# x of the first six steps set on the diagonal from one transfer, and an opening in another order

### What is the reference?

```python
h = tok(x, W, bias, ln1_g, ln1_b, ln2_g, ln2_b)   # layernorm of 16x16 patches, matmul 768 -> 256, layernorm
h = concatenate([h, txt], axis=1)                  # 196 image tokens + 77 text tokens
# attn, on every second token of _layernorm(h), rms-normed and projected to x_proj and gate:
def step(h, xt):
    h = tanh(h * A + xt[:, :, None] * Bm)
    return h, h @ c_sum + Dv * xt
h_last, ys = scan(step, h0, swapaxes(x_proj, 0, 1))
out = (swapaxes(ys, 0, 1) * silu(gate)) @ w_out.T + b_out      # repeated for the two tokens of a step
h = h + out
h = h + ffn(_layernorm(h))                         # silu(gate) * up, hidden 768, integer weights
```

### What does the change do?

One transfer (`load_row`, issued by ScalarE) brings x of the first six steps as plain rows; for these steps VectorE (steps 0, 1, 3; a bitwise and with a mask) and GpSimd (steps 2, 4, 5; a product with a 0/1 table) write the diagonal form to `x_first`, which lies in the output buffer. All 16 diagonal loads of group 0 are issued by SP and awaited from step 6 on. The opening has another order: spread rows ahead of the sums of W, 10 warming matmuls in place of 18 and none in two later places, raw loads of the odd halves, b_out and w_out issued later and by ScalarE, and the raw statistics of the odd tokens of group 0 inside the scan.

```diff
-T_COLS = 23
+T_LANE = 23
+T_COLS = T_LANE + 16
+
+
+FIRST = 6
+FIRST_DVE, FIRST_POOL = (0, 1, 3), (2, 4, 5)
...
-    ("tok_affine", "pool", 0, 1, (507,)), ("raw_stats", "dve", 1, 2, (5, 7)), ("raw_stats", "dve", 1, 5, (9,)), ("raw_rstd", "pool", 1, 1, (102,)),
-    ("tok_in", "dve", 1, 3, (13, 15, 21)), ("tok_rstd", "pool", 1, 1, (255,)), ("tok_norm", "pool", 1, 1, (277,)),
-    ("tok_affine", "pool", 1, 1, (291,)), ("xa_turn", "pe", 1, 0, (6,)), ("xaT", "act", 1, 0, (9,)), ("proj", "pe", 1, 0, (12, 14, 16, 18)),
+    ("tok_affine", "pool", 0, 1, (507,)), ("raw_stats", "dve", 0, 2, (7, 9)), ("raw_stats", "dve", 0, 5, (10,)), ("raw_rstd", "pool", 0, 1, (112,)),
+    ("raw_stats", "dve", 1, 2, (11, 13)), ("raw_stats", "dve", 1, 5, (14,)), ("raw_rstd", "pool", 1, 1, (152,)),
+    ("tok_in", "dve", 1, 3, (17, 25, 27)), ("tok_rstd", "pool", 1, 1, (287,)), ("tok_norm", "pool", 1, 1, (301,)),
+    ("tok_affine", "pool", 1, 1, (315,)), ("xa_turn", "pe", 1, 0, (6,)), ("xaT", "act", 1, 0, (9,)), ("proj", "pe", 1, 0, (12, 14, 16, 18)),
...
-WARM_START, WARM_LOAD, WARM_NORM, WARM_SPREAD = 18, 6, 22, 6
+WARM_START, WARM_NORM, WARM_SPREAD = 10, 22, 0
...
+        x_first = outs[:, :, :, :].rearrange("p n u d -> p (n u d)").bitcast(FP16).rearrange("p (t k) -> p t k", t=FIRST)
+        col = excess[:, 0:D]
...
+        def load_row(eng):
+
+            eng.wait_ge(parts_wr[0], 16)
+            by_row = scan_scr[0].rearrange("(c l) d u x t -> (l d u x) c t", l=CHUNK)
+            eng.dma_start(x_row[:, :, :], by_row[:, :, 0:FIRST * B]).then_inc(row_ld, 16)
...
+        def first_of(t):
+            return x_first[:, t, :], x_row[:, :, :].rearrange("p c t -> p (c t)")
+
+        def set_first_vector(dve, t):
+
+            dve.wait_ge(s_lane, 16)
+            dve.wait_ge(row_ld, 16)
+            to, row = (v.bitcast(INT32).rearrange("p (c w) -> p c w", c=CHUNKS) for v in first_of(t))
+            shape = [128, CHUNKS, CHUNK, B // 2]
+            dve.tensor_tensor(to.rearrange("p c (l w) -> p c l w", l=CHUNK),
+                              row[:, :, t * B // 2:(t + 1) * B // 2].unsqueeze(2).to_broadcast(shape),
+                              lane[:, :].unsqueeze(1).unsqueeze(3).to_broadcast(shape), ALU.bitwise_and).then_inc(first_dve, 1)
+
+        def set_first_pool(gp, t):
+
+            gp.wait_ge(s_tab, 16)
+            gp.wait_ge(row_ld, 16)
+            to, row = (v.rearrange("p (c w) -> p c w", c=CHUNKS) for v in first_of(t))
+            shape = [128, CHUNKS, CHUNK, B]
+            gp.tensor_tensor(to.rearrange("p c (l b) -> p c l b", l=CHUNK),
+                             row[:, :, t * B:(t + 1) * B].unsqueeze(2).to_broadcast(shape),
+                             tab[:, T_LANE:T_LANE + CHUNK].unsqueeze(1).unsqueeze(3).to_broadcast(shape), ALU.mult).then_inc(first_pool, 1)
...
-            dve.wait_ge(s_colsum, 1)
-            dve.scalar_tensor_tensor(tok_c[0:e, :], POSTS[0:e, 0:D], raw_minus[0:e, 0:1], tok_bias[0:e, :], ALU.mult, ALU.add).then_inc(s_shift, 1)
+            if g == 0:
+                dve.wait_ge(s_colsum, 1)
+            else:
+                dve.wait_ge(s_col, 1)
+            dve.scalar_tensor_tensor(tok_c[0:e, :], (POSTS[0:e, 0:D], col[0:e, :])[g], raw_minus[0:e, 0:1], tok_bias[0:e, :], ALU.mult, ALU.add).then_inc(s_shift, 1)
...
-            clear_second(sc, 0, 1)
+            clear_second(sc, 0, 2)
             sc.wait_ge(s_rows_ps, 1)
             sc.activation(rows[:, 1:3, :].rearrange("e a d -> e (a d)"), PRE[0:EVEN, 0:2 * D], ACT.Copy).then_inc(s_rows, 1)
+            clear_second(sc, 2, 3)
             sc.dma_start(ident[:, :], unit).then_inc(s_ident, 16)
-            sc.dma_start(bias_r[:, :], b_out.to_broadcast([BIAS_ROWS, D])).then_inc(s_bout, 16)
-            clear_second(sc, 1, 2)
             sc.wait_ge(s_sums_ps, 1)
             sc.activation(sums[:, :], EMB[0:2, 0:D], ACT.Copy).then_inc(s_sums, 1)
             sc.wait_ge(s_bias, 1)
             sc.activation(tok_bias[:, :], Y[0:EVEN, 0:D], ACT.Copy).then_inc(s_row, 1)
-            clear_second(sc, 2, CLEARS_ACT)
+            clear_second(sc, 3, CLEARS_ACT)
             sc.wait_ge(s_tab, 16)
             sc.wait_ge(s_win, 16)
             for j in range(DB):
                 sc.activation(in_w[:, j, :], in_w[:, j, :], ACT.Copy, scale=tab[:, T_NORM + j:T_NORM + j + 1]).then_inc(s_in, 1)
+            sc.dma_start(lane[:, :], lanes).then_inc(s_lane, 16)
+            for g in range(2):
+                load_half_raw(sc, g, 1)
+            sc.dma_start(bias_r[:, :], b_out.to_broadcast([BIAS_ROWS, D])).then_inc(s_bout, 16)
+            sc.dma_start(out_w[:, :, :], w_out).then_inc(s_wout, 16)
...
-            if n == PARTS * GROUP_AT[g]:
+            if n == PARTS * max(GROUP_AT[g], FIRST):
                 pe.wait_ge(diag_ld[g % 2], 16 * CHUNK * (g // 2 + 1))
+            if t in FIRST_DVE and p == 0:
+                pe.wait_ge(first_dve, FIRST_DVE.index(t) + 1)
+            if t in FIRST_POOL and p == 0:
+                pe.wait_ge(first_pool, FIRST_POOL.index(t) + 1)
             pe.wait_ge(grown, n + 1)
             for k in range(PART_CHUNKS):
                 c = p * PART_CHUNKS + k
-                mm = pe.matmul(U[p][:, k * CHUNK * B:(k + 1) * CHUNK * B], b_st[:, c, :], x_diag[g % 2][:, c, :, tb:tb + B],
+                if t < FIRST:
+                    x_t = x_first[:, t, c * CHUNK * B:(c + 1) * CHUNK * B]
+                else:
+                    x_t = x_diag[g % 2][:, c, :, tb:tb + B]
+                mm = pe.matmul(U[p][:, k * CHUNK * B:(k + 1) * CHUNK * B], b_st[:, c, :], x_t,
                                start=False, stop=True, skip_group_check=True)
...
-                        pe.wait_ge(s_shift, FIRST_NORMS)
+                        pe.wait_ge(s_shift, 1)
+                        pe.wait_ge(s_col, 1)
...
+                load_half(sp, 0, 1)
                 load_half_raw(sp, 1, 0)
-                load_half(sp, 0, 1)
                 load_half(sp, 1, 1)
-                load_half_raw(sp, 0, 1)
-                load_half_raw(sp, 1, 1)
-                sp.dma_start(out_w[:, :, :], w_out).then_inc(s_wout, 16)
                 write_parts(sp, 0)
-                set_diagonal(sp, 0, 0, CHUNK // 2)
+                set_diagonal(sp, 0, 0, CHUNK)
...
                     vector_stage(dve, "raw_stats", 1, k)
+                dve.tensor_copy(col[:, :], POSTS[:, 0:D]).then_inc(s_col, 1)
+                for n in range(PARTS):
+                    grow(dve, n)
                 for k in range(3):
                     vector_stage(dve, "tok_in", 1, k)
+                for t in FIRST_DVE[0:2]:
+                    set_first_vector(dve, t)
                 centre_first(dve, 1)
-                vector_stage(dve, "raw_stats", 0, 2)
+                for n in range(PARTS, 2 * PARTS):
+                    grow(dve, n)
                 norm_first(dve, 1)
                 for k in range(2):
                     vector_stage(dve, "ln_stats", 1, k)
-                for n in range(PARTS):
+                for n in range(2 * PARTS, 3 * PARTS):
                     grow(dve, n)
-                for k in (3, 5):
-                    vector_stage(dve, "raw_stats", 0, k)
-                for n in range(PARTS, 2 * PARTS):
-                    grow(dve, n)
+                set_first_vector(dve, FIRST_DVE[2])
                 xa_first(dve, 1)
-                for n in range(2 * PARTS, TOTAL):
+                for n in range(3 * PARTS, TOTAL):
...
-                set_diagonal(sc, 0, CHUNK // 2, CHUNK)
+                load_row(sc)
...
-                pool_stage(gp, "raw_rstd", 0, 1)
+                set_first_pool(gp, FIRST_POOL[0])
                 pool_stage(gp, "ln_rstd", 1, 0)
+                for t in FIRST_POOL[1:]:
+                    set_first_pool(gp, t)
...
                 keep_warm(pe, UP, WARM_START)
-                weight_sums(pe, 0)
                 spread_rows(pe)
-                keep_warm(pe, UP, WARM_LOAD)
                 for n in range(W_PIECES):
-                    if n >= 1:
-                        weight_sums(pe, n)
+                    weight_sums(pe, n)
```

More of the change, by code:

```diff
@@ L97 @@
     ("tok_in", "dve", 0, 3, (37, 39, 39)), ("tok_rstd", "pool", 0, 1, (425,)), ("tok_norm", "pool", 0, 1, (487,)),
-    ("tok_affine", "pool", 0, 1, (507,)), ("raw_stats", "dve", 1, 2, (5, 7)), ("raw_stats", "dve", 1, 5, (9,)), ("raw_rstd", "pool", 1, 1, (102,)),
-    ("tok_in", "dve", 1, 3, (13, 15, 21)), ("tok_rstd", "pool", 1, 1, (255,)), ("tok_norm", "pool", 1, 1, (277,)),
-    ("tok_affine", "pool", 1, 1, (291,)), ("xa_turn", "pe", 1, 0, (6,)), ("xaT", "act", 1, 0, (9,)), ("proj", "pe", 1, 0, (12, 14, 16, 18)),
+    ("tok_affine", "pool", 0, 1, (507,)), ("raw_stats", "dve", 0, 2, (7, 9)), ("raw_stats", "dve", 0, 5, (10,)), ("raw_rstd", "pool", 0, 1, (112,)),
+    ("raw_stats", "dve", 1, 2, (11, 13)), ("raw_stats", "dve", 1, 5, (14,)), ("raw_rstd", "pool", 1, 1, (152,)),
```

(15 more changed lines are left out.)

### What does the profiler show before the change?

The page is one execution under the profiler, slowest core; times in us unless marked ns, Lnnn a source line. Parts: engine busy times, 40 slices in busy tenths (PEclk is TensorE's granted clock), DMA queues, the critical chain, the costliest instruction groups (busy, mean ns, idle before and its releaser), DMA issues.

```text
span 235.7 us, 7400 instructions; the slowest of 8 cores (234.3 to 235.7 us)
## 1 busy us (share of the span) xinstructions
PE 216.6 (92%) x2974; PEld 145.3 (62%) x2974; DVE 171.7 (73%) x461; ACT 149.5 (63%) x405; POOL 95.8 (41%) x192
## 2 busy tenths in 40 slices
PE   8998859998989898899998999999999999999992
PEld 4467636654556454567754687557775666656791
DVE  7448777868977888666788767987678678775642
ACT  5365235688898998565776757766657766665230
POOL 6022358173655344702437612184307242264440
PEclk9999985999999999999999999999999999999999
DMA  6984269952100120000020001110000200000102
GB/s 154 250 230 129 54 145 301 263 170 38 54 3 4 39 34 0 3 3 0 26 44 10 4 3 35 28 38 3 3 0 28 43 17 21 21 0 3 36 3 60
DMA packets 12081, 13.55 MB, mean 57 GB/s; under 512 B 7621, under 2 KB 9096, under 8 KB 12045
## 3 DMA queue, kind: packets, MB, share of 16 engines
q1 hardware_dynamic: 10585, 10.38, 17.7%
q0 software_dynamic: 432, 2.36, 3.5%
q10 hardware_dynamic: 1028, 0.31, 0.8%
HBM read 10.80 MB, written 2.24 MB: 55 GB/s over the span
## 4 chain that ended last, share of the span: by engine, by line
PE 64%; DVE 18%; ACT 9%; issue 5%; POOL 3%; DVEq 0%
PE U L1128 17%; PE Y L1143 12%; DVE U L652 9%; ACT h L906 5%; PE PRE L1216 4%; PE EMB L1191 4%; PE UP L1270 3%; PE POSTS L1298 3%; PE POSTS L1299 3%; PE GATE L1270 3%; ACT excess L916 3%; PE EMB L1235 2%; PE UP L1078 2%; PE UP L1271 2%; PE GATE L1271 2%
## 5 line engine op out<-in xcount | busy, mean ns | idle before, releaser
L652 DVE TENSOR_TENSOR U<-h,U 128x256 f32<-128x256 f32 x274 | 114.7, 426 | 40.3 <-ACT h L906 36.9
L906 ACT ACTIVATE h<-U 128x256 f32<-128x256 f32 x274 | 104.5, 383 | 55.0 <-PE U L1128 49.9
L1128 PE MATMUL U<-x_diag,b_st 128*128 128x64 f16 x1096 | 83.2, 200 | 11.5 <-DVE U L652 7.4
L1128 PEld LDWEIGHTS U<-x_diag,b_st 128*128 128x128 f16 x1096 | 58.3, 99 | 49.0 <-DVE U L652 38.9
L1143 PE MATMUL Y<-h,read_st 128*32 128x128 f32 x1096 | 59.3, 289 | 0.1
L1143 PEld LDWEIGHTS Y<-h,read_st 128*32 128x32 f32 x1096 | 21.7, 109 | 8.6 <-ACT h L906 0.4
L1068 POOL CAST act_h<-act 128x400 f16<-128x400 f32 (+3 forms) x15 | 7.6, 507 | 23.1 <-DVE act L838 23.1
L1191 PE MATMUL EMB<-w_st,x_in 128*100 128x256 f32 (+1 forms) x48 | 15.6, 408 | 0.0
L1298 PE MATMUL POSTS<-down_w,act_h 128*100 128x256 bf16 (+3 forms) x60 | 15.3, 280 | 0.0
L1299 PE MATMUL POSTS<-down_w,act_l 128*100 128x256 bf16 (+3 forms) x60 | 15.0, 275 | 0.0
L1270 PE MATMUL UP<-fx_h,up_w 128*128 128x200 f16 (+3 forms) x60 | 14.8, 254 | 0.2 <-DVE act L838 0.2
(11 more groups left out here) (185 smaller groups left out, 332.5 us busy)
## 6 DMA issues: line engine op xcount, KB each, us to landing
w_st<-W SPq DMA_DIRECT2D x2, 384.0 KB, 5.6
gate_w<-w_gate POOLq DMA_DIRECT2D x1, 768.0 KB, 11.8
up_w<-w_up POOLq DMA_DIRECT2D x1, 768.0 KB, 15.4
down_w<-w_down POOLq DMA_DIRECT2D x1, 768.0 KB, 16.6
x_in<-xT SPq DMA_DIRECT2D x1, 624.0 KB, 12.4
raw<-xtok SPq DMA_DIRECT2D x1, 624.0 KB
x_in<-xT SPq DMA_DIRECT2D x2, 300.0 KB, 10.6
raw<-xtok SPq DMA_DIRECT2D x2, 300.0 KB
```

The costliest lines, as they stand in the source:

```text
L652: dve.tensor_tensor(U[p][:, 0:PART].rearrange("p (l b) -> p l b", b=B), h[:, before % RING, cols_of(p)].rearrange("p (l b) -> p l b", b=B) ...
L906: sc.activation(h[:, t % RING, cols_of(p)], U[p][:, 0:PART], ACT.Tanh, scale=1.0 / U_SCALE).then_inc(squashed, 1)
L1128: mm = pe.matmul(U[p][:, k * CHUNK * B:(k + 1) * CHUNK * B], b_st[:, c, :], x_diag[g % 2][:, c, :, tb:tb + B], start=False, stop=True, ski ...
```

### How fast was the old version?

| What | Before |
|---|---|
| Time, median of 3 | 237.7 us |
| The profiled execution's own time | 237.54 us |
| Its span, slowest core | 235.7 us |
| PE busy | 216.6 us (92%) |
| DVE busy | 171.7 us (73%) |
| ACT busy | 149.5 us (63%) |
| POOL busy | 95.8 us (41%) |
| Mean granted clock of the cores | 0.985 to 0.996 |
| First matmul of the scan | 31.61 us |

### What was predicted before the run?

Bound by a chain of latencies where the change acts: TensorE's opening, VectorE's token norms, then the transfer of x. Terms -0.5 - 0.7 + 0.4 + 0.2, about -0.6 us, gave 237.1 us, range 235.8 to 238.8.

### Did it help?

Change in run time: +5.2%.

The changed kernel takes 250.11 us (median of 4 runs, 249.54 to 250.62) against 237.69 us before: ratio 1.0521, 95% interval 1.0495 to 1.0546. It is 12.4 us slower; the forecast was 237.1 us.

What follows compares the result with a forecast made beforehand.

Steps and rivals of the forecast that it cites:

- these statistics, with one set of x, at +0.4 us: First scan steps: three raw statistics of 0.56 us and one set of x move between the growths, giving back 0.4 us.
- The opening, forecast at -0.5 us: Before the first embedding: six warming matmuls of 0.83 us go; transfers of W and x may catch part, so -0.5 us.
- its strongest way to slower: Opening: with 10 warming matmuls TensorE idles and stays slow, all gain lost, about 239 us; slower overall had chance 0.23.
- From x to the first matmul, forecast at -0.7 us: First step: some 2.5 us of issuing off, 1.3 us for pieces and 0.5 us for setting x added, net -0.7 us.
- The 1.3 us for the row's small pieces: First step, transfer of x: an estimated 1.3 us added for its 1024 pieces of 48 bytes going out at once.
- The sets of x in diagonal form, forecast at 0.5 us each on VectorE and 1.3 us on GpSimd: First steps: 0.5 us for the vector operation setting x; GpSimd's three sets 1.3 us each, from 0.67 for half the columns.
- The step by which the order lets GpSimd's sets finish in time: First steps: the order lets GpSimd's three sets of 1.3 us each finish before the steps that need them.
- The lower clock before the scan, forecast at 0 to +0.5 us: Before the first step: warming gone, clock already 0.50 from 35 to 40 us, a like fall expected, 0 to +0.5 us.

### Why was the prediction wrong?

**Main cause.** The scan runs in slots, two to a step, and the tokens come in groups that share two buffers. The raw load of group 2 overwrites the buffer of group 0, and so waits for three statistics of group 0 that the change moved into slots 7 to 10 of the scan. It was issued at 43.07 us instead of 31.58, landed 13.5 us later beside the feed-forward weights, and stopped VectorE and the scan for 6.3 us in slot 19. With the three statistics put back ahead of the scan, and nothing else, the stop was gone and the kernel took 243.18 us instead of 250.11. The prediction put these statistics, with one set of x, at +0.4 us of VectorE time. It priced them as work on VectorE and never asked who waits for them: they free the buffer of group 2, and SP issues in order behind that wait. This is the step that failed most.

**The opening, forecast at -0.5 us.** The prediction took off the removed warming matmuls. Measured, x_parts came 2.4 us later (26.14 against 23.74 us). Six embedding matmuls took 2.76 us at 1.2 GHz instead of 1.46 us at 2.4 GHz, after fewer warming matmuls and an idle stretch of 1.65 us, with one-row matmuls ahead of the sums. So the step that took 0.5 us off for the removed matmuls missed in sign. With 18 warming matmuls alone half of the cores were fast early and the time did not move (250.55 us); with number and order both as before it fell to 247.59 us. The prediction had named too few warming matmuls as its strongest way to slower, not the order, and put the whole at some 2 us over its forecast, to 239 us. The Trainium skill, TensorE: Matmul & The Clock Gate, section "What's actually happening", says that the low clock is the default and that activity releases it. The trace agrees as far as it goes: the same six matmuls at two speeds, the slow one after less work and an idle stretch.

**From x to the first matmul, forecast at -0.7 us.** This step, one transfer of x in place of waiting for all 16, was right in direction. On the two profiled cores the size agrees too: 7.87 us before (31.61 - 23.74) and 7.15 us now (33.29 - 26.14). That is luck of the cores. Over all eight the mean fell from 8.2 us (7.6 to 8.9) to 6.6 (6.0 to 7.4), so this stretch is 1.6 us shorter, over twice the forecast. The 1.3 us for the row's small pieces had no row behind it; on the profiled cores the row landed 3.3 us after its issue had ended, where the last diagonal load had landed after 2.1.

**The sets of x in diagonal form, forecast at 0.5 us each on VectorE and 1.3 us on GpSimd.** Alone they take 0.42 us and 1.07 to 1.29 us, so the prices were right and the concurrency was not. The step by which the order lets GpSimd's sets finish in time, at no cost to VectorE, failed: where GpSimd was at work on a set, VectorE's set took 1.27 and 2.82 us. With all six on VectorE each took 0.42 us and the kernel 248.60 us, 1.5 us less.

**The lower clock before the scan, forecast at 0 to +0.5 us.** The prediction expected a fall like the one before the change, and it was longer. The profiled core had 0.50 in the whole window from 40 to 45 us, where the kernel before had 0.91, and a second fall after the stop, with 0.50 from 55 to 60 us. No run separates its cost from the waits that bring it about.

**The sum.** Undone one at a time the statistics are worth 6.9 us, the opening 2.5 and the sets 1.5; together 8.9 (241.21 us), less than the 10.9 that these add up to. With the second half of the 16 diagonal loads issued by ScalarE again as well it is 241.27 us, against 237.97 for the kernel before beside it. That leaves 3.3 us, and there the trace of the slowest core shows GpSimd waiting for the diagonal loads of group 0 until 37.32 us (its load of gate_w, which comes behind that wait, went out at 33.61 before) and VectorE waiting 2.57 us for GpSimd. In that trace the row's pieces hold ScalarE's queue until 28.9 us, and the diagonal loads behind them move until 35.95 us, beside the loads of group 2, of which the raw one went out at 29.83 us instead of 31.44; of VectorE's wait, 0.9 us is GpSimd's `raw_rstd` of group 0, which the change moved into the slots. No run separates these, nor the later slots of group 1's work, so what the last 3.3 us are made of stays open. The forecast did not have the loads behind the row at all.

### What carries over to other kernels?

An operation that reads a buffer is also the gate of the next load into it. Before moving it later, follow the buffer to its next load, and that load to its first reader; the price is not the operation's own time. Put work on VectorE and GpSimd at the same time only after checking in a trace that one does not hold up the other: here 0.42 us became 1.27 and 2.82. Where a kernel's time is that of the slowest of several cores, look at every core's opening: with 18 warming matmuls alone four of eight cores were cured, and the time did not move. And compare a step over all cores: one pair of them gave 0.7 us for a gain of 1.6.

### What did the runs show of the hardware?

- In one and the same program SP issued faster on some cores than on others. In the changed kernel the 16 diagonal loads take SP 5.53 to 5.54 us on cores 0, 2, 4 and 6 and 7.40 to 7.41 us on cores 1, 3, 5 and 7. I had expected one figure. The timelines of cores 0 and 1:

```profile
27.78 5.53 SPq L598 DMA_DIRECT2D x_diag<-scan_scr  x16
```

```profile
27.74 7.41 SPq L598 DMA_DIRECT2D x_diag<-scan_scr  x16
```

- A VectorE operation that was kept out by GpSimd did not get in between GpSimd operations that follow each other: begun at 36.92 us, it took 2.82 us and ended about 0.3 us after the second of two sets of 1.07 us each, and it took 2.82 to 2.83 us on all eight cores.
- With one and the same program (the changed kernel with 18 warming matmuls), cores took the higher TensorE speed some 8 us apart: on core 7 the spread rows at 4.85 us were already fast (1.10 us), on core 4 the six embedding matmuls at 10.53 us still slow (2.86 us).
